# A four-layer image kernel: query halves loaded apart from the frame, values in another image buffer, known weight loads in the order, deformable sums in PSUM by pairs

### What does this kernel compute?

```python
# layer 0, of the normalized image xc: convolutions of 1x1, 3x3 and 5x5, then a depthwise 3x3 of all
qkv = concatenate([conv(xc, W1, 0), conv(xc, W3, 1), conv(xc, W5, 2)], axis=1)
qkv = conv(qkv, Wdw, 1, groups=3 * c)
q, k, v = split(qkv, 3, axis=1)            # q and k then get unit length in each of 8 heads
...
# layer 2: for each pixel and each of 9 taps, four corners at a learnt offset, then a product
v1 = gather(pad_x, y1i, x1i)
v2 = gather(pad_x, y1i, x2i)
v3 = gather(pad_x, y2i, x1i)
v4 = gather(pad_x, y2i, x2i)
value = (hh * hw * v1 + hh * lw * v2 + lh * hw * v3 + lh * lw * v4) * mask[..., None]
out = einsum('nhwc,cf->nhwf', value, w)
```

### Which lines change?

- Each half of the queries is loaded alone, with one row beyond it, into a buffer of its own (`q_rows`), the first at the start of the plane steps.
- The first value block's image is `frame[:, 1]`; the second's is `spare`, the first key block's. Only the second waits for the depthwise taps of a key block.
- The scheduler is told when a raw weight load can have landed, counts the turn of values as 3.7 us, and one pair of halves is swapped in the list; the copies of the last value half move into the turn.
- The deformable sums go two taps at a time: the first products and the running sums are in PSUM, the third sum writes to SBUF, and ScalarE moves the turned values of two taps in one instruction.

```diff
-HALVES = (((0, 0), 0), ((1, 0), 0), ((1, 0), 1), ((0, 0), 1), ((1, 1), 0), ((1, 1), 1), ((0, 1), 0), ((0, 1), 1),
+HALVES = (((0, 0), 0), ((1, 0), 0), ((1, 0), 1), ((0, 0), 1), ((1, 1), 0), ((0, 1), 0), ((1, 1), 1), ((0, 1), 1),
...
+Q_ROWS = SIDE // 2 + 1
+REUSED = {(2, 1): (1, 0)}
...
-LATE = {"out": 0.9, "sums": 2.2, "invert": 0.8, "low": 2.2, "turn": 0.8, "image": 12.0, "pe": 22.0}
+LATE = {"out": 0.9, "sums": 2.2, "invert": 0.8, "low": 2.2, "turn": 0.8, "image": 8.0, "raw": (4.5, 7.5), "pe": 22.0}
...
         if step == "weights":
-            return after(*([("piece", 2 * at[0] - 3, PIECES - 1)] if at[0] >= 2 else []))
+            i = made.index(at)
+            loaded = after(("weights", *made[i - 1])) + LATE["raw"][units[at[0]][0][0] - 1] if i else 0.0
+            return max(loaded, after(*([("piece", 2 * at[0] - 3, PIECES - 1)] if at[0] >= 2 else [])))
...
-            kind, ob = blk
-            if kind == 0:
-                return frame[:, 1, 0:PX]
-            return spare[:, :] if ob == 0 else frame[:, 0, 0:PX]
+            return {(1, 0): spare[:, :], (1, 1): frame[:, 0, 0:PX], (2, 0): frame[:, 1, 0:PX], (2, 1): spare[:, :]}[blk]
...
-                def load_q(ob):
-                    act.dma_start(frame[:, 1, 0:PX], q_dram[ob, :, :]).then_inc(q_loaded, 16)
+                def load_q(i):
+                    (kind, ob), h = HALVES[Q_HALVES[i]]
+                    at = h * (PX - Q_ROWS * SIDE)
+                    act.dma_start(q_rows[:, :], q_dram[ob, :, at:at + Q_ROWS * SIDE]).then_inc(q_loaded, 16)
...
-                    if blk[0] == 2 and pair == PAIRS[0]:
-                        dve.wait_ge(deep, HALVES.index(((1, blk[1]), 1)) + 1)
+                    if blk in REUSED and pair == PAIRS[0]:
+                        dve.wait_ge(deep, HALVES.index((REUSED[blk], 1)) + 1)
...
+        ps_v = n.ps("ps_v", [P, BANKS, 2, C])
...
+                def first_products(p):
+                    if p >= BANKS:
+                        act.wait_ge(step, STEPS * (p - BANKS + 1))
+                    for h in range(2):
+                        m = 2 * p + h
+                        wait_gathered(act, m)
+                        act.activation(ps_v[:, p % BANKS, h, :], g[:, m % GS, 0:C], ACT.Identity,
+                                       scale=CW[:, m:m + 1, 0]).then_inc(first, 1)
...
+                            v = ps_v[:, p % BANKS, h, :]
+                            dve.scalar_tensor_tensor(out=val[:, m % VS, :] if q == 3 else v,
+                                                     in0=g[:, m % GS, q * C:(q + 1) * C], scalar=CW[:, m:m + 1, q], in1=v,
+                                                     op0=ALU.mult, op1=ALU.add).then_inc(step, 1)
```

More of the change, by code:

```diff
@@ L150, in points_of @@
     return (2 * pair, 2 * pair + 1)
-HALVES = (((0, 0), 0), ((1, 0), 0), ((1, 0), 1), ((0, 0), 1), ((1, 1), 0), ((1, 1), 1), ((0, 1), 0), ((0, 1), 1),
+HALVES = (((0, 0), 0), ((1, 0), 0), ((1, 0), 1), ((0, 0), 1), ((1, 1), 0), ((0, 1), 0), ((1, 1), 1), ((0, 1), 1),
           ((2, 0), 0), ((2, 0), 1), ((2, 1), 0), ((2, 1), 1))
+Q_HALVES = tuple(n for n, (blk, h) in enumerate(HALVES) if blk[0] == 0)
+Q_ROWS = SIDE // 2 + 1
+REUSED = {(2, 1): (1, 0)}
 TURNS = tuple(n for n, (blk, h) in enumerate(HALVES) if blk[0] == 2)
@@ L156 @@
 PIECES = 4
-SPENT = {"piece": (2.7, 4.4), "sums": 1.2, "spread": 1.2, "turn": 4.0, "diagonal": 7.8, "planes": 7.4,
+SPENT = {"piece": (2.7, 4.4), "sums": 1.2, "spread": 1.2, "turn": 3.7, "diagonal": 7.8, "planes": 7.4,
          "weights": (1.8, 4.0), "out": (1.4, 4.2), "invert": 3.8, "unit": 2.5, "low": 2.3, "diagonals": 2.3, "tap": 2.3}
-LATE = {"out": 0.9, "sums": 2.2, "invert": 0.8, "low": 2.2, "turn": 0.8, "image": 12.0, "pe": 22.0}
+LATE = {"out": 0.9, "sums": 2.2, "invert": 0.8, "low": 2.2, "turn": 0.8, "image": 8.0, "raw": (4.5, 7.5), "pe": 22.0}
 def conv_schedule():
@@ L165, in conv_schedule @@
     normed = [n for n in range(len(HALVES)) if n not in TURNS]
+    made = [(u, ib) for u, (blk, pair) in enumerate(units) if pair and u for ib in range(CB)]
     ended = {}
@@ L191, in ready @@
         if step == "out":
-            (kind, ob), pair = units[at[0] // 2]
-            image = [("tap", HALVES.index(((1, ob), 1)), 8)] if kind == 2 and pair == PAIRS[0] else []
+            blk, pair = units[at[0] // 2]
+            image = [("tap", HALVES.index((REUSED[blk], 1)), 8)] if blk in REUSED and pair == PAIRS[0] else []
             return max(after(("piece", at[0], PIECES - 1)) + LATE[step], after(*image))
         if step == "weights":
-            return after(*([("piece", 2 * at[0] - 3, PIECES - 1)] if at[0] >= 2 else []))
+            i = made.index(at)
+            loaded = after(("weights", *made[i - 1])) + LATE["raw"][units[at[0]][0][0] - 1] if i else 0.0
+            return max(loaded, after(*([("piece", 2 * at[0] - 3, PIECES - 1)] if at[0] >= 2 else [])))
         if step == "invert":
@@ L209, in ready @@
                 return max(buffer, after(*outs_of((kind, ob))))
-            image = [("tap", HALVES.index(((0, 0), 1)), 8)] if ob else [("planes", 0, b) for b in range(CB)]
-            return max(buffer, after(*image) + LATE["image"])
+            before = Q_HALVES.index(at[0]) - 1
+            image = after(("tap", Q_HALVES[before], 8)) if before >= 0 else LATE["pe"]
+            return max(buffer, image + LATE["image"], after(*[("planes", 0, b) for b in range(CB)]))
         return 0.0
@@ L227, in conv_schedule @@
               "dve": {"out": [(i,) for i in range(2 * len(units))],
-                      "weights": [(u, ib) for u, (blk, pair) in enumerate(units) if pair and u for ib in range(CB)],
+                      "weights": list(made),
                       "planes": [(pair, b) for pair in PAIRS for b in range(CB)], "low": [(n,) for n in normed],
@@ L249, in conv_qkv @@
         spare = n.sb("spare", [P, PX])
+        q_rows = n.sb("q_rows", [P, Q_ROWS * SIDE])
         ring = n.sb("w_points", [P, WINO_SLOTS, 2, 5 * P])
@@ L520, in keep_v @@
                     blk, h = HALVES[at]
+                    if at == ON_TENSOR:
+                        act.wait_ge(v_turned, TC * (j - 1))
+                        for c in range(TC):
+                            act.wait_ge(m_done, 2 * NU + c + 1)
+                            act.activation(work[:, at % 2, c * CH:(c + 1) * CH], pm[:, c // 2, c % 2, :],
+                                           ACT.Identity).then_inc(m_copied, 1)
                     out = vt_dram.rearrange("(b h) p n -> b h p n", b=CB)
@@ L536, in _ @@
                 for step, *at in order:
-                    if step == "planes" and at == [PAIRS[-1], CB - 1]:
-                        act.wait_ge(planes, 4 * len(PAIRS))
+                    if step == "planes" and at == [PAIRS[0], 0]:
                         load_q(0)
@@ L545, in _ @@
                         act.activation(minus[:, i % 2, :], pm[:, i % 2, 1, :], ACT.Identity).then_inc(m_copied, 1)
-                    elif step == "tap" and at == [HALVES.index(((0, 0), 1)), 8]:
+                    elif step == "tap" and at[0] in Q_HALVES[:-1] and at[1] == 8:
                         act.wait_ge(deep, at[0] + 1)
-                        load_q(1)
+                        load_q(Q_HALVES.index(at[0]) + 1)
                     elif step == "sums":
@@ L554, in _ @@
                         store_halves(normed_halves.index(*at), *at)
[L555 to L560, removed]
                     elif step == "turn":
@@ L726, in tap @@
                     x0, x1 = max(0, -dx), min(SIDE, SIDE - dx)
-                    src = padded(image(blk), SIDE)[:, y0 + dy:y1 + dy, x0 + dx:x1 + dx]
+                    if kind == 0:
+                        top = h * (SIDE - Q_ROWS)
+                        src = padded(q_rows[:, :], SIDE)[:, y0 + dy - top:y1 + dy - top, x0 + dx:x1 + dx]
+                    else:
+                        src = padded(image(blk), SIDE)[:, y0 + dy:y1 + dy, x0 + dx:x1 + dx]
                     dst = padded(work[:, at % 2, :], SIDE)[:, y0 - h * rows:y1 - h * rows, x0:x1]
@@ L731, in tap @@
                         if kind == 0:
-                            dve.wait_ge(q_loaded, 16 * (ob + 1))
+                            dve.wait_ge(q_loaded, 16 * (Q_HALVES.index(at) + 1))
                         else:
@@ L1651, in deform @@
         VS = 6
-        TS = 3
-        BEHIND = 3
+        BANKS = 2
+        BEHIND = 2
+        PAIRS_IN_GROUP = GT * TAPS // 2
         g = n.sb("gathered", [P, GS, 4 * C])
@@ L1656, in deform @@
         vt = n.sb("val_turned", [P, 2, TAPS, CB, GT * P])
-        ps_t = n.ps("ps_t", [P, TS, 2 * CB, P])
+        ps_v = n.ps("ps_v", [P, BANKS, 2, C])
+        ps_t = n.ps("ps_t", [P, BANKS, 2, CB, P])
         ps_o = n.ps("ps_o", [P, 2, CB, CH])
@@ L1665, in deform, with wait_gathered @@
         added = n.sem("added")
[L1667 to L1674, removed]
+        STEPS = 6
+        def wait_gathered(eng, m):
```

(97 more changed lines are left out.)

### What does the profiler show before the change?

How to read it: one execution, slowest core, us unless ns; L and a number is a source line. 1 busy time by engine, 2 the same in 40 slices (tenths; PEclk the granted TensorE clock), 3 DMA queues, 4 the chain that set the end, 5 groups by cost and what they waited for, 6 DMA issues and landing times. The chain is left out here.

```text
span 2994.6 us, 59375 instructions
## 1 busy us (share of the span) xinstructions
PE 2596.4 (87%) x23458; PEld 1426.4 (48%) x23458; DVE 2228.8 (74%) x2747; ACT 1695.0 (57%) x2727; POOL 390.8 (13%) x332
## 2 busy tenths in 40 slices
PE   6994999889999999999999687847777789878978
PEld 2441343445545555555666353423333454566565
DVE  6878889678988898898888522277777733776786
ACT  3001101189999999999999104044444432587663
POOL 0000000000000000000000001078888820000000
PEclk9996999989999999999999888959999999878857
DMA  4230321230110101011010204598898830000002
GB/s 159 76 132 36 125 109 46 73 116 4 42 42 7 39 7 42 4 42 42 7 39 7 82 2 132 146 367 305 317 339 315 332 120 1 5 2 2 2 2 113
DMA packets 98610, 282.91 MB, mean 94 GB/s; under 512 B 12172, under 2 KB 44428, under 8 KB 94452
## 3 DMA queue, kind: packets, MB, share of 16 engines
q0 software_dynamic: 42112, 152.08, 13.8%
q1 hardware_dynamic: 43036, 106.25, 11.8%
q10 hardware_dynamic: 13216, 20.97, 2.0%
HBM read 231.92 MB, written 47.34 MB: 93 GB/s over the span
## 5 line engine op out<-in xcount | busy, mean ns | idle before, releaser
L978 ACT ACTIVATE att_exp<-att_scores,att_affine_now 128x1368 f32<-128x1368 f32 x771 | 1034.5, 1402 | 13.6 <-PE att_scores L909 12.4
L909 PE MATMUL att_scores<-att_q_stack,att_k_stack 128*32 128x456 f16 x9276 | 816.0, 359 | 26.7 <-DMA att_k_stack<-unit_parts 17.7
L943 PE MATMUL att_pv<-att_exp,att_v_stack 128*32 128x456 f32 x4608 | 772.3, 548 | 0.8 <-issue 0.8
L1040 DVE TENSOR_TENSOR att_exp_sum<-att_exp_sum,att_exp 128x1368 f32<-128x1368 f32 x384 | 607.9, 1583 | 20.3 <-ACT att_exp L978 2.6
L923 PE MATMUL att_pv<-att_exp_sum,att_pick 128*32 128x456 f32 x1158 | 539.5, 548 | 0.0
L909 PEld LDWEIGHTS att_scores<-att_q_stack,att_k_stack 128*32 128x32 f16 x9276 | 345.7, 96 | 398.3 <-ACT att_exp L978 217.4
L1743 DVE SCALAR_TENSOR_TENSOR dcn_val<-dcn_gathered,corners_weight,dcn_val 128x256 f32<-128x256 f32 x864 | 348.7, 477 | 105.8 <-ACT dcn_val L1702 105.7
L397 PE MATMUL conv_pm<-conv_points,conv_w_points 128*128 128x504 f32 (+2 forms) x928 | 404.3, 596 | 23.9 <-DVE conv_spare L693 18.2
L1683 POOL DMA_INDIRECT dcn_gathered<-corner_table,corners_index x288 | 371.6, 1290 | 213.6 <-SPq L1676 126.1
L1036 DVE TENSOR_TENSOR att_exp_sum<-att_exp 128x1368 f32<-128x1368 f32 x192 | 303.9, 1583 | 112.6 <-ACT att_exp L978 112.6
L397 PEld LDWEIGHTS conv_pm<-conv_points,conv_w_points 128*128 128x128 f32 x928 | 177.7, 193 | 252.7 <-issue 224.8
(11 more groups left out here) (252 smaller groups left out, 2634.9 us busy)
## 6 DMA issues: line engine op xcount, KB each, us to landing
corner_table<-off_x_turned SPq DMA_DIRECT2D x64, 256.0 KB, 3.8
conv_w_even<-in_w_v SPq DMA_DIRECT2D x12, 960.0 KB, 5.0
att_q_stack<-unit_parts SPq DMA_DIRECT2D x36, 256.0 KB, 6.1
att_k_stack<-unit_parts SPq DMA_DIRECT2D x36, 256.0 KB, 7.0
unit_parts<-conv_stage ACTq DMA_DIRECT2D x8, 1024.0 KB, 4.0
conv_w_odd<-in_w_v SPq DMA_DIRECT2D x12, 640.0 KB, 6.2
conv_w_even<-in_w_k SPq DMA_DIRECT2D x12, 384.0 KB, 3.1
att_v_stack<-v_turned SPq DMA_DIRECT2D x9, 512.0 KB, 9.3
```

The lines of the kernel that those rows point to most:

```text
L909: mm = pe.matmul(sc[k:k + HD, mt % 2, c, 0:QC], ks[:, s, mt * P + k:mt * P + k + HD], qs[:, s, BEGIN[nb] + c * QC:BEGIN[nb] + (c + 1) * QC ...
L943: mm = pe.matmul(pv[c * HD:(c + 1) * HD, slot, 0:QC], vs[s][:, mt, :], e[:, mt % R, c, :], start=mt == 0, stop=mt == MT - 1)
L978: act.activation(e[:, mt % R, :, :], sc[:, mt % 2, :, 0:QC], ACT.Exp, scale=rate, bias=cur[:, slot, 1:2]).then_inc(exped, 1)
L1040: dve.tensor_tensor(t, t, e[:, at + k, :, :], ALU.add).then_inc(added, 1)
```

### How fast was the old version?

| what | us |
|---|---|
| median of the timed runs | 3020.03 |
| the profiled execution's own time | 2996.41 |
| its span in the trace | 2994.6 |
| TensorE busy (share of the span) | 2596.4 (87%) |
| VectorE busy | 2228.8 (74%) |
| ScalarE busy | 1695.0 (57%) |
| the 864 corner sums of VectorE (L1743), mean 477 ns | 348.7 busy |
| the 288 first products of ScalarE (L1702), mean 500 ns | 140.5 busy |
| the 288 moves of turned values (L1713), mean 379 ns | 109.2 busy |
| bytes moved by the queue that gathers | 152.08 MB |

### What did the forecast say?

It took TensorE and VectorE, late by turns, to bound the convolutions and the gathers to start the deformable layer's chain. 3020 - 32 (raw-weight waits) - 3 (drain) gave about 2985 us, range 2945 to 3022 with 8 chances in 10.

### What happened to the run time?

The edit saved 4.7% of the run time.

The changed kernel takes 2870.03 us (median of 4 runs, 2869.2 to 2871.19); the kernel before took 3011.8 us beside it (4 runs, 2997.02 to 3026.3). The ratio is 0.953, with a 95% interval of 0.9476 to 0.9583: faster by some 142 us.

What follows compares the result with a forecast made beforehand.

Steps and rivals of the forecast that it cites:

- Shorter ScalarE work and sums in PSUM act behind the gathers, so I count 0, or 3 us at the drain.: Deformable layer: its chain starts at the gathers, so shorter ScalarE work and PSUM sums gain 0, or 3 us at the drain.
- GpSimd's short waits for a buffer (0.3 us at most): Deformable layer: GpSimd never waits more than 0.3 us for a free buffer, while ScalarE waits 91.2 us for gathers.
- should win back some three quarters, about 32 us: Convolutions: taps put into VectorE's 42.4 us of waits for raw weights win back about 32 us, the term counted.
- TensorE's filled hole is what lets it come through, not a second gain.: Convolutions, 200 to 300 us: TensorE running on in its 44 us hole lets VectorE's 32 us through, adding no gain.
- The other side: Deformable sums: accumulating in PSUM costs 200 ns more per sum, giving 91 us back, about 3075 us; slower by over 1%: 0.11.
- slack of 0.57 us in each pair of taps: Deformable layer: VectorE has about 78.5 / 138 = 0.57 us spare per pair of taps, 95 ns for each of six sums.

### Why was the prediction right in direction and far too small?

The main cause of the measured gain is in the deformable layer. VectorE's sums took both their tensors from SBUF, and while such sums ran back to back GpSimd's gathers could be held up until the run ended, the longest for 10.78 us; with the running sum in PSUM the longest gather is 1.03 us. Putting the sums back into SBUF, with all else as changed, cost 80.4 us of the 142 us. The rest is the convolutions: letting the scheduler take raw weight loads as present again cost 50.0 us, putting the value blocks' images back into the key blocks' buffers 19.0 us (together these are more than 142 us: the last two, undone apart, cost 69.0 us, and all the changes to the convolutions moved the start of attention by only 58.3 us).

- **The step that failed: "Shorter ScalarE work and sums in PSUM act behind the gathers, so I count 0, or 3 us at the drain."** The sums do come behind the gathers in the data, but they also set how fast gathers are issued. The forecast took GpSimd's short waits for a buffer (0.3 us at most) as proof that VectorE doesn't hold it. Those are waits on semaphores, before an instruction; the hold-up is inside the instruction. The profile of the kernel before showed it: its page has a mean gather of 1290 ns, and the view of the tile a median of 944 ns and a longest gather of 10.78 us. A gather that lasts ten times its median is held by something. The excess of the mean over the median, 0.346 us for each of 288 gathers, is 100 us in all; the change took 81.4 us out of first to last gather. Three runs separate which property of the sums does it, against the changed kernel's 2870.03 us. With ScalarE's product written to SBUF and read from there as each sum's second operand, and VectorE's writes as changed, the kernel took 2950.33 us. With ScalarE as changed too, and the second operand read from the gathered buffer in SBUF, it took 2945.62 us. With all sums written to SBUF, but the second operand in PSUM, it took 2871.66 us. (All three leave out the running sum.) It is the second read from SBUF.
- The Trainium skill, "SBUF — State Buffer", section "Who interferes with whom", says that a VectorE instruction with two SBUF inputs contends with a GpSimd instruction that reads SBUF, since its second input comes through a shared read interface. The runs agree: gathers of up to 11.98 us with two SBUF inputs, none over 1.04 us with one. The hold-up here is longer than one instruction: the gather of 10.78 us lasted through some 25 sums of VectorE and ended 0.82 us after the run's last.
- **An order that puts taps into VectorE's waits for raw weights "should win back some three quarters, about 32 us".** The mechanism was right and the size too small: with the order again taking raw loads as present, and nothing else undone, attention started 47.7 us later and the kernel took 2920.04 us. The sum counted waits from 55 us on, 42.4 us; from 0 us they are 50.3 us, and all but 3.5 us went, not three quarters.
- **"TensorE's filled hole is what lets it come through, not a second gain."** Half wrong: with the value blocks back in the key blocks' buffers TensorE lost 25.7 us in one wait, and the time rose by 19.0 us while VectorE waited only 3.7 us for raw weights. VectorE stayed busy through the hole (49.6 of 50 us), but later waited 9.4 us for TensorE's last products. So the filled hole is a gain of its own. The other image was not the whole of it either: of the hole's 44.4 us, 27.0 us were waits for the unit length of queries and keys, which did not come back in this run; which part of the change removed them was not tried.
- **The other side, sums in PSUM that cost 200 ns more each,** didn't come about: they last 481 ns on the mean where they write to PSUM and 473 ns where they write to SBUF, against 477 ns before. Its slack of 0.57 us in each pair of taps was misread too: the 78.5 us of waits are of 1990 to 2400 us, in which the trace has 756 sums, 126 pairs and not 138, and so 0.62 us.
- The order by pairs gained nothing that shows: with pairs kept and sums in SBUF the kernel took 2950.45 us, 60.2 us below the kernel before as timed beside it (3010.63 us), and the convolutions account for 58.3 us of that. The order was not tried alone with the sums in PSUM as changed.

### What carries over to other kernels?

Where GpSimd issues gathers, compare the longest and the median of its DMA instructions before believing that it waits for nothing: a hold-up inside an instruction is no wait. If VectorE runs operations of two tensors beside it, try one of the two in PSUM; it cost VectorE nothing here. And an order built from estimated durations has to know every transfer that a step waits for: one missing term left VectorE idle for 47 us that other ready work could fill.

### What did the runs show of the hardware?

- The hold-up is irregular: a gather is late until VectorE's run of sums breaks, at the longest until VectorE has no gathered data left and then waits (7.46 us once, 8.71 us once). Kernels with it spread by 15 to 29 us from run to run (2942.85 to 2957.51, 2995.43 to 3023.7 and 2997.02 to 3026.3 us), those without by 2 to 4 us (2869.2 to 2871.19 and 2918.28 to 2922.31 us).
- Without it the core's DMA moved 402 to 405 GB/s over 100 us of gathers, against 324 to 327 before, and a gather that waited for no buffer followed the one before it after 1.24 us (0.94 us and 0.30 us between two).
- Inside a run of two-SBUF sums many gathers still pass: in the kernel before, 55 of the 134 gathers that lie wholly inside a run took at most 0.96 us; in the changed kernel, all 215. What decides which gather is held was not tried.
